# Block-local attention with global tokens: another order on TensorE, the values' bias folded into the output, two vector operations moved or joined

## The diff under test

- TensorE projects queries and keys of groups 0 to 2 first, and `scores(0)` comes ahead of `token_values`, `scores(1)` ahead of `shifted_values`.
- The values' bias is no longer added to the values by matmuls with a row of ones (4 in each of the two value projections). The softmax weights sum to one, so it is added once to the output: `values_bias` multiplies the output weights with the bias (four matmuls of one column), and the last addition takes that column too.
- For odd units the multiplication with the mask of weights and the maximum over all keys become one `tensor_tensor_reduce`, followed by a change of sign of one column.
- The product that spreads `en` over the mask moves from VectorE (in `after`) to GpSimd (in `normalise`), behind the normalisation of the same unit.
- `project_out(0)` and `project_out(1)` are issued at step 16 ahead of `transposes(14)`, `project_out(2)` with `values_bias` at step 18; before, they were issued at steps 17, 18 and 19.

```diff
                 def token_values():
                     for t in range(NT):
                         o = banks[:, VALUES_BANK, t * P:(t + 1) * P]
-                        mm(o, h[:, t * P:(t + 1) * P], w["wi_wv"], stop=False)
-                        m = mm(o, win_ones, w["wi_bv"], start=False)
+                        m = mm(o, h[:, t * P:(t + 1) * P], w["wi_wv"])
...
+                def values_bias():
+                    pe.wait_ge(*due("far_step", 16))
+                    for g in range(G):
+                        m = mm(banks[:, 1, 0:1], w["wi_wo"][:, g * P:(g + 1) * P], w["wi_bv"][:, g:g + 1],
+                               start=(g == 0), stop=(g == G - 1))
...
-                for i in range(4):
+                for i in range(6):
                     project(i)
-                token_values()
-                project(4)
-                project(5)
                 for n in range(UNITS_W + 4):
                     if n < UNITS_W:
                         scores(n)
                     if n == 0:
+                        token_values()
+                    if n == 1:
                         shifted_values()
-                    if n == 1:
                         project(6)
                         project(7)
                     if n == 2:
                         away_values()
+                    if n == UNITS_W:
+                        project_out(0)
+                        project_out(1)
+                    if n == UNITS_W + 2:
+                        values_bias()
+                        project_out(2)
...
-                    if n >= UNITS_W + 1:
-                        project_out(n - UNITS_W - 1)
                 project_out(G - 1)
...
# VectorE, peak(n), odd units
-                        dve.tensor_tensor(diff[:, n % 2, 0:L], o, late["win_weight"], ALU.mult).then_inc(sig["far_step"], 1)
+                        dve.tensor_tensor_reduce(diff[:, n % 2, 0:L], o, late["win_weight"], 1.0, LOWEST, ALU.mult, ALU.max,
+                                                 fartop[:, pr % 2, :]).then_inc(sig["far_step"], 1)
                         dve.wait_ge(*due("far_step", 2 * pr + 1))
-                        dve.tensor_reduce(negtop[:, pr % 2, :], diff[:, n % 2, 0:L], AX.X, ALU.max, negate=True)\
+                        dve.tensor_scalar(negtop[:, pr % 2, :], fartop[:, pr % 2, :], -1.0, None, ALU.mult)\
                             .then_inc(sig["far_step"], 1)
# VectorE, after(n)
-                        dve.wait_ge(*due("norm_ready", u - 1))
+                        dve.wait_ge(*due("mask_ready", u - 1))
...
-                    dve.wait_ge(*due("scaled", u + 1))
-                    rows = em[...]; own = late["win_wmask"]...
-                    dve.tensor_tensor(rows, bc(en[...], 3, NW), bc(own, 2, J), ALU.mult).then_inc(sig["mask_ready"], 1)
...
-                dve.tensor_tensor(xT[:, :], xT[:, :], banks[:, 0, :], ALU.add)
+                dve.scalar_tensor_tensor(xT[:, :], banks[:, 0, :], banks[:, 1, 0:1], xT[:, :], ALU.add, ALU.add)
# GpSimd, normalise(u), behind the normalisation
+                    pool.wait_ge(*due("scaled", u + 1))
+                    if u >= 4:
+                        pool.wait_ge(*due("et_ready", g - 1))
+                    pool.wait_ge(*due("norm_ready", u + 1))
+                    rows = em[...]; own = late["win_wmask"]...
+                    pool.tensor_tensor(rows, bc(en[...], 3, NW), bc(own, 2, J), ALU.mult).then_inc(sig["mask_ready"], 1)
```

More of the change, by code:

```diff
@@ L190, in lay_out @@
     a["wi_wq"], a["wi_wk"], a["wi_wv"] = pad_cols(n(s + "wq").T), pad_cols(n(s + "wk").T), n(s + "wv").T
-    a["wi_bqk"], a["wi_bv"] = bias_cols(n(s + "bq"), n(s + "bk")), n(s + "bv").reshape(1, P)
+    a["wi_bqk"], a["wi_bv"] = bias_cols(n(s + "bq"), n(s + "bk")), pad_rows(n(s + "bv").reshape(P, 1))
     a["wi_wo"] = pad_rows(n(s + "wo").T, n(s + "bo"))
@@ L440, in hybrid_network @@
         assert W.take(NT, H, 32).shape == va.shape
-        win_ones = W.take(P, rows=1)
         win_rounded = W.take(2, L).bitcast(F32R)
@@ L453, in hybrid_network @@
         top, den, en = W.take(2, 8), W.take(2, 8), W.take(2, 8)
-        negtop = W.take(2, 1)
+        negtop, fartop = W.take(2, 1), W.take(2, 1)
+        LOWEST = -3.0e38
         W = Arena(work, stage_temps)
@@ L853, in shifted_values @@
                         if n < NT - 1:
-                            mm(o, h[:, at:at + P], w["wi_wv"], stop=False)
+                            mm(o, h[:, at:at + P], w["wi_wv"])
                         else:
-                            mm(o[0:BLK, :], h[:, at:at + BLK], w["wi_wv"], stop=False)
-                            mm(o[BLK:P, :], h[:, 0:BLK], w["wi_wv"], stop=False)
-                        m = mm(o, win_ones, w["wi_bv"], start=False)
+                            mm(o[0:BLK, :], h[:, at:at + BLK], w["wi_wv"])
+                            m = mm(o[BLK:P, :], h[:, 0:BLK], w["wi_wv"])
                     m.then_inc(sig["dup_ready"], 1)
@@ L1374, in after @@
                     dve.tensor_tensor(en[:, u % 2, :], far, den[:, u % 2, :], ALU.mult).then_inc(sig["scaled"], 1)
-                    g, tp = u // 2, u % 2
-                    if u >= 4:
-                        dve.wait_ge(*due("et_ready", g - 1))
-                    dve.wait_ge(*due("scaled", u + 1))
[L1379 to L1382, removed]
                 def join_globals(g):
@@ L2102, in norm @@
                         pool.memset(vd[64 * x:64 * (x + 1), :, :, 32 * x + HD:32 * x + HD + 1], 1.0).then_inc(values_clear, 1)
-                    pool.memset(win_ones, 1.0)
             def attend_window():
@@ L2126, in normalise @@
                         .then_inc(sig["norm_ready"], 1)
+                    g, tp = u // 2, u % 2
+                    pool.wait_ge(*due("scaled", u + 1))
+                    if u >= 4:
+                        pool.wait_ge(*due("et_ready", g - 1))
+                    pool.wait_ge(*due("norm_ready", u + 1))
+                    rows = em[:, g % 2, 2 * tp:2 * tp + 2, :].rearrange("p t (j n) -> p t j n", j=J)
+                    own = late["win_wmask"].rearrange("p (t n) -> p t n", t=NT)[:, 2 * tp:2 * tp + 2, :]
+                    pool.tensor_tensor(rows, bc(en[:, u % 2, :].rearrange("p (t j) -> p t j", t=2), 3, NW), bc(own, 2, J),
+                                       ALU.mult).then_inc(sig["mask_ready"], 1)
                 spread_heads(0)
@@ L2131, in attend_window @@
                 normalise(0)
-                pool.wait_ge(*due("norm_ready", 1))
+                pool.wait_ge(*due("mask_ready", 1))
                 spread_heads(2)
@@ L2135, in attend_window @@
                 normalise(1)
-                pool.wait_ge(*due("norm_ready", 2))
+                pool.wait_ge(*due("mask_ready", 2))
                 spread_heads(3)
@@ L2140, in attend_window @@
                     normalise(u)
+                    pool.wait_ge(*due("mask_ready", u + 1))
             def attend(kind):
```

## The program it belongs to

```python
def _L1_attn_b_ref(x, wq, bq, wk, bk, wv, bv, wo, bo):      # 16 heads of 8, W = G = 64
    q, k, v = x @ wq.T + bq, x @ wk.T + bk, x @ wv.T + bv
    loc = einsum('bnihd,bnjhd->bnihj', qw, kw) * scale      # within a block of 64
    scores = zeros(...); scores.at[own block].set(loc)
    gi = arange(0, S, S // G)                               # the global tokens
    scores = scores.at[gi, :, gi].add(einsum(q[gi], k[gi]) * scale)
    attn = softmax(scores, axis=-1)
    out = einsum('bihj,bjhd->bihd', attn, v)
    return out @ wo.T + bo
```

## The kernel as it stood

| what | value |
|---|---|
| median of the runs | 1019.91 us |
| the profiled execution's own time | 1021.32 us |
| its span (slowest core, core 4) | 1019.5 us |
| spans of the eight cores | 1010.8 to 1019.5 us |
| mean granted TensorE clock, core 4 | 0.879 of full |
| busy in the whole span | PE 87%, weight loads 49%, DVE 46%, ACT 32%, POOL 10% |

### Profiler output for the unedited kernel

The page is one execution under the profiler, slowest core; times in us unless marked ns, Lnnn a source line. Parts: engine busy times, 40 slices in busy tenths (PEclk is TensorE's granted clock), DMA queues, the critical chain, the costliest instruction groups (busy, mean ns, idle before and its releaser), DMA issues.

```text
span 1019.5 us, 10814 instructions; the slowest of 8 cores (1010.8 to 1019.5 us)
## 1 busy us (share of the span) xinstructions
PE 889.8 (87%) x4192; PEld 497.5 (49%) x4209; DVE 464.8 (46%) x947; ACT 325.9 (32%) x488; POOL 97.1 (10%) x112
## 2 busy tenths in 40 slices
PE   6787888839999889998899797997799989778998
PEld 3587754513454435654445433785344445543443
DVE  1165532355972435651786163552323336833332
ACT  1253102103465304441455412442122235532221
POOL 0075300021000001000100000100100023100000
PEclk9777956658999788997999988998799997999999
DMA  7920000000000000000000002000000000000000
GB/s 194 286 63 1 2 0 1 1 0 0 1 1 1 1 0 1 2 1 1 1 1 1 0 1 82 2 1 1 1 0 1 0 1 1 1 2 0 1 0 10
DMA packets 10551, 16.85 MB, mean 17 GB/s; under 512 B 4034, under 2 KB 7108, under 8 KB 9988
## 3 DMA queue, kind: packets, MB, share of 16 engines
q1 hardware_dynamic: 10500, 16.16, 5.4%
HBM read 15.89 MB, written 0.26 MB: 16 GB/s over the span
## 4 chain that ended last, share of the span: by engine, by line
PE 65%; DVE 13%; issue 5%; ACT 4%; POOL 1%; POOLq 0%; ACTq 0%; DVEq 0%; PEldq 0%
PE banks L628 63%; DVE work L1442 4%; ACT work L1806 2%; ACT L1806 1%; PE banks L733 1%; POOL work L2125 1%; DVE hT L1322 0%; DVE delta L1698 0%; ACT sq L1806 0%; POOLq L591 0%; DVE ident_b L1781 0%; ACT km L1806 0%; PE banks L904 0%; DVE work L1577 0%; DVE qa L1459 0%
## 5 line engine op out<-in xcount | busy, mean ns | idle before, releaser
L1806 ACT ACTIVATE work<-banks 128x512 f32<-128x512 f32 (+8 forms) x266 | 177.7, 679 | 306.4 <-PE banks L628 299.4
L628 PE MATMUL banks<-work,weights 128*128 128x512 f32 (+3 forms) x440 | 220.9, 623 | 7.2 <-DVE work L1577 2.3
L1442 DVE TENSOR_REDUCE work<-banks 128x1 f32<-128x512 f32 (+5 forms) x256 | 132.3, 544 | 49.4 <-PE banks L628 48.0
L628 PE MATMUL banks<-delta 128*128 128x128 f32 (+7 forms) x700 | 121.4, 358 | 23.3 <-DVE delta L1670 7.9
L628 PEld LDWEIGHTS banks<-work,weights 128*128 128x128 f32 (+2 forms) x440 | 82.7, 197 | 109.7 <-issue 93.2
L628 PEld LDWEIGHTS banks<-delta 128*128 128x128 f32 (+2 forms) x700 | 91.8, 223 | 50.1 <-issue 29.9
L628 PE MATMUL banks<-km,qs 128*128 128x512 f32 (+5 forms) x256 | 100.9, 417 | 7.2 <-DVE work L1442 2.7
L1636 DVE TENSOR_TENSOR work<-work,banks 128x512 f32<-128x512 f32 x64 | 43.9, 687 | 122.2 <-ACT work L1806 122.2
L628 PE MATMUL banks<-zeros_b 128*128 128x512 bf16 (+2 forms) x360 | 89.1, 340 | 1.7 <-issue 1.0
L628 PE MATMUL banks<-hT,weights 128*128 128x512 f32 x156 | 85.8, 642 | 1.7 <-PEq L591 1.0
L628 PE MATMUL banks<-qa,km 128*128 128x512 f32 (+5 forms) x256 | 73.2, 372 | 0.6 <-DVE qa L1459 0.2
(11 more groups left out here) (240 smaller groups left out, 868.0 us busy)
## 6 DMA issues: line engine op xcount, KB each, us to landing
weights<-in_mo_gate SPq DMA_DIRECT2D x1, 2048.0 KB
weights<-in_mo_up SPq DMA_DIRECT2D x1, 2048.0 KB
weights<-in_mo_down SPq DMA_DIRECT2D x1, 2048.0 KB, 8.6
weights<-in_ff_w SPq DMA_DIRECT2D x1, 1024.0 KB
delta<-in_de_taps SPq DMA_DIRECT2D x1, 768.0 KB, 6.0
delta<-in_levels SPq DMA_DIRECT2D x1, 320.0 KB, 5.7
delta<-in_band_qk SPq DMA_DIRECT2D x1, 320.0 KB
delta<-in_band_kq SPq DMA_DIRECT2D x1, 320.0 KB
```

The source lines that it names most:

```text
L628: return pe.matmul(o, lhsT, rhs, start=start, stop=stop, skip_group_check=True)
L1442: dve.tensor_reduce(mx[:, g % 2, n:n + 1], s1[:, i % 2, 0:e - a], AX.X, ALU.max)\
L1806: return act.activation(o, i, fn, **k)
```

## On the chip

The kernel now needs 1.2% less time.

The changed kernel takes 1008.95 us, the median of four runs (1005.52 to 1010.17), against 1020.28 us of the kernel before on the same chip: a ratio of 0.9883, 95% interval 0.9858 to 0.9908, which is 11.9 us less. The stage is repeatable to a tenth of a microsecond on most cores, the whole only to some 3 us, as the time before the stage differs from core to core (its start lies between 824.8 and 834.9 us in one execution). So most of what follows compares stretches of the stage, and names the whole beside them. The ratios leave out executions in which the cores of one die took some per cent longer at a lower granted clock.

What follows compares the result with a forecast made beforehand. The stage was taken to lie alone on the path: 4 to 5 us saved in the head and 3.5 in the loop, 0 to 1 lost in the tail, about 7.5 us less, so 1012.5 us (8 in 10 between 1008.5 and 1017).

Steps and rivals of the forecast that it cites:

- The stage is alone on the path: Whole stage: nothing else runs beside it on the path, so what it loses the whole time loses.
- Head, 4 to 5 us: Before the loop: scores ahead of values start the first maximum near 841 us, and bias matmuls go; 4 to 5 us saved.
- the price of the bias matmuls: In the head: eight one-row bias matmuls, counted at 0.24 us each, are gone.
- is fed about 842.9 us as before: In the head: ScalarE still waits for the values until about 842.9 us, but then finds both projections ready.
- Loop, 0.5 us in each period: In the loop's cycle: the maximum's 0.69 us goes, a change of sign returns some 0.15; about 0.5 us saved per period.
- the loop's sum, 3.5 us for seven periods: Whole loop: about 0.5 us saved in each of seven periods, 3.5 us together.
- The mask lies off the cycle: In the loop: the mask's 0.90 us on VectorE is mostly off the cycle; on GpSimd it delays nothing there.
- Tail, 0 to 1 us lost: After the loop: two output projections fill TensorE's 1.78 us wait, overrunning about 0.5 us; bias adds a little; 0 to 1 lost.
- The way named to a slower kernel: Joined operation takes about twice 0.69 us, GpSimd is held up, low clock eats the head's gain: 1023 us; slower, chance 0.06.

## Review

### Why the prediction was right in direction and too small

Forecast were 7.5 us less, 1012.5 us with 1008.5 as the lower bound. The measured ratio makes 1008.0 us of the 1019.91 us it started from, 11.9 us less (1005.4 to 1010.5 us by the ratio's interval). Below, the stage is cut in three: the head, from the end of the norm to VectorE's product of the first odd unit after the transposes of unit 0; the loop, the six periods from there to the last odd unit's product; and the tail, up to the end of the addition to `x`.

The main cause of the 11.9 us is two parts of the change: the maximum joined with the product, and the one-row bias matmuls taken out. Put apart again in the changed kernel, the maximum gave back 6.7 us in the stage and the next one (0.9956 instead of 0.9883 in the whole); the bias matmuls put back gave back 3.3 us there (0.9900). By the same measure the output projections' new place is worth 1.7 us, the mask's new engine and the head's new order 0.1 us each. (These are medians over the cores of stage and next stage together.) The five add up to the 11.9 us that the two stages lost, but they need not: what a part is worth depends on the others. On the kernel before, the head's order alone took 2.8 us off the head, and in the changed kernel it is worth 0.1 us; the bias folded alone, on the kernel before, took 7.1 us off the head, but only 2.8 us off the two stages and 0.13% off the whole (interval 0.9972 to 1.0002). The joined maximum alone, on the kernel before, was not run.

- **The stage is alone on the path: right.** Stage and next stage together lost 11.9 us, and so did the whole.
- **Head, 4 to 5 us, mostly from the scores' place ahead of the values: wrong cause, and too small.** The head lost 7.7 us. The scores did come early, as forecast (the first maximum 6.6 us after the norm instead of 13.4), but with the old order put back the head still lost 7.5 us. The step that failed is the price of the bias matmuls, and with it that ScalarE "is fed about 842.9 us as before": it was fed 7.0 us after the norm instead of 8.9 us. Eight one-row matmuls had been counted at 0.24 us, 1.9 us in all; 0.24 us is one pass, and each matmul is two. With the rows put back in the changed kernel the four tiles of the first value projection took 3.2 us instead of 0.8, both at full clock, and those of the second 4.7 us instead of 1.1, as the clock fell among them to its lower level (granted clock 0.50 from 843.5 us on). The head took 4.9 us longer by them. Without the rows TensorE is no longer the head's limit; ScalarE is, and the order on TensorE hardly matters. With the rows in, the order was worth 2.8 us.
- **Loop, 0.5 us in each period from one odd unit to the next, from the maximum: right; the loop's sum, 3.5 us for seven periods: too small.** The joined operation takes 0.69 us plus 0.08 us to read the accumulator, and the periods went from 5.4 and 5.8 us in turn to 4.91 and 5.34 us. The six periods lost 4.4 us, not 2.9: a stretch at the low clock (a period of 7.3 instead of 5.8 us, on most cores) went too. TensorE's waits for GpSimd in the loop, up to 2.0 us before, were then 1.0 us at most on most cores. With the maximum apart again stretches at the low clock were back, and the loop took 36.7 us.
- **The mask lies off the cycle: right.** With it back on VectorE the six periods took 31.0 us instead of 30.8. What it does to the whole stayed open (ratio 0.9918 against 0.9883, with intervals that overlap).
- **Tail, 0 to 1 us lost: wrong.** It gained 1.3 us. The new place of the output projections fills TensorE's wait of 1.78 us as forecast, and the bias column, forecast to add a little, costs 1.0 us. What was missed is that the clock no longer falls behind that wait; with the old places put back, the transposes took 1.09 us instead of 0.60 and the tail 15.2 us instead of 13.4.
- **Not in the sum at all: the next stage, 1.5 us longer.** TensorE's timeline of the next norm's first matmuls, before and changed, shows 1.0 us of it: the low clock now falls there.

```profile
909.54 1.13 PE L628 MATMUL banks<-xT,center 128*128 128x512 f32 x2 [0.81 <-DVEq L591]
```

```profile
896.89 2.08 PE L628 MATMUL banks<-xT,center 128*128 128x512 f32 x2 [0.88 <-DVEq L591]
```

The way named to a slower kernel was not taken: the joined product and maximum took 0.69 us and not twice that, GpSimd's normalisation 1.04 us before and after, and the stage had less of the low clock, not more: the granted clock over it was 0.89 before and is 0.97 now.

Summed, the terms given were 7.5 us and should have been 7.7 + 4.4 + 1.3 - 1.5 = 11.9 us. Of the 4.4 us between them the head has 3.2, the loop 0.9, the tail 1.8, and the next stage takes 1.5 back: the true price of the bias rows, and TensorE's clock, which had been named only as a danger. The loop's term was right for its reason; the head's gain came, but not from the scores' place that was named first for it.

### What to carry to other kernels

Add a bias where it meets the fewest matmuls: a matmul with one row of weights took what a full one takes here, and the full one beside it took longer too. Before a loop is shortened elsewhere, look at what TensorE waits for in it: half a microsecond put back into the cycle made 3.2 us in six periods and brought 2.7 us of low clock with it, and of a gain of 7.1 us in the head, made alone, 2.8 us were left behind the next stage, as the loop, the tail and that stage took longer. Judge a reordering only against the engine that is the limit after the other changes are in: the head's order was worth 2.8 us there while TensorE was the limit, and 0.1 us once ScalarE was.

### What the runs showed of the hardware

- A matmul with one row of weights takes as long as one with 128 rows: 0.48 against 0.49 us. The Trainium skill, "TensorE: Matmul & The Clock Gate", section "Why this matters for your kernels", says that a single matmul with 32 rows takes the time of one with 128; the trace shows the same for one row. Alternating the two was dear: 0.42 us from start to start of each matmul of two passes, where four of the full kind in a row took 0.81 us, 0.20 each. TensorE's weight loads, below first of the kernel with the rows put back, then of the changed one, start 0.42 us apart there for 0.29 us of work, and without the rows eight of them take 0.98 us in a row. Whether the change of shape or the adding onto the same output is what costs was not separated.

```profile
837.77 0.29 PEld L629 LDWEIGHTS banks<-weights,work 1*128 1x128 f32 x2
838.19 0.30 PEld L629 LDWEIGHTS banks<-weights,hT 128*128 128x128 f32 x2
```

```profile
840.71 0.98 PEld L628 LDWEIGHTS banks<-weights,hT 128*128 128x128 f32 x8
```

- The granted clock, 2.4 GHz in a stretch at 1.00 and 1.2 GHz at 0.50, fell behind waits of 0.9 to 2.6 us in several of these kernels, but not behind each of them: in the kernel before TensorE waited 2.00 us, up to 863.35 us, and kept the full clock. Nor does it need a wait: with the bias rows put back it fell at about 842 us, after TensorE had worked without one since 836.9 us. Where it falls repeats from core to core only in groups (the tail of 15.7 and 18.9 us with the bias folded alone), so a low-clock stretch that one change removes may return in the next stage. What decides it these runs don't settle.
- A joined product and maximum over 512 columns, with one input in PSUM, took 0.68 to 0.69 us, as long as the product alone, and 0.08 us for the accumulator.
- A product of 128x64 on VectorE took 0.28 us by itself and 0.90 us beside GpSimd's product of 1.04 us, ending with it.
